# Side work of the sine MLP spread over its tiles, a later request for the projection's bank, and one scan step moved

### What is the reference?

```python
# block 1: state-space scan and a GELU MLP
h = softplus(layernorm(x) * ln1_w)
dbc = h @ W_dbc.T                      # 64 + 16 + 16 columns: delta, B, C
delta = softplus(dbc[:, :64] @ W_dt.T + b_dt)
for n in range(16):                    # 16 scan steps, each over all 512 tokens
    state_n[t] = exp(-delta * exp(A_log[n])) * state_n[t-1] + delta * h * B[:, n]
    y += state_n * C[:, n]
h = h + y + h * Dp
m = gelu(layernorm(h) * ln2_w @ W_fc.T) @ W_proj.T
x = layernorm(x + h + m)
# block 2: causal attention of 16 heads, then the two best of 8 experts
# block 3: full attention of 16 heads with LoRA weights
# block 4: sine MLP
hidden = x @ W1 + b1                   # 1024 features
q = hidden + (cos(p) * w_real + sin(p) * w_imag) * 0.1 * w_imag * sin(p + 0.1 * hidden)
x = layernorm(x + relu(q) @ W2 + b2)
```

### Which lines change?

Four edits. The side jobs of the sine MLP, which stood behind tiles 1, 2, 3, 4, 6 and 8, stand behind tiles 1 to 8 one by one; the job that reads the dbc product moves from tile 6 to tile 7. In both MLPs TensorE waits for the collecting bank at its first product (m == lag) instead of ahead of the first feature tile. Of the scan steps, 12 leaves the second exchange wait and goes to slot 0 of the second attention, where 13 moves from slot 1 to 2 and 14 from 4 to 5. Since a line of the attention holds back the scan of the last step of the exchange wait until four maxima are done, it is now step 11 whose scan comes there. The queue's moves of maxima and loads of C rows are reordered accordingly.

```diff
-SCAN_X0, SCAN_A0, SCAN_MOE, SCAN_X1, SCAN_A1 = (0,), (1, 2, 3, 4, 5, 6, 7), (8, 9, 10), (11, 12), (13, 14, 15)
-SLOT_OF = {1: 0, 2: 2, 3: 5, 4: 7, 5: 9, 6: 11, 7: 13, 13: 1, 14: 4, 15: 7}
+SCAN_X0, SCAN_A0, SCAN_MOE, SCAN_X1, SCAN_A1 = (0,), (1, 2, 3, 4, 5, 6, 7), (8, 9, 10), (11,), (12, 13, 14, 15)
+SLOT_OF = {1: 0, 2: 2, 3: 5, 4: 7, 5: 9, 6: 11, 7: 13, 12: 0, 13: 2, 14: 5, 15: 7}
...
                 c_rows(13)
                 move_m(seq, 1, 0)
+                move_m(seq, 1, 1)
                 c_rows(14)
-                move_m(seq, 1, 1)
+                move_m(seq, 1, 2)
                 c_rows(15)
-                move_m(seq, 1, 2)
                 move_m(seq, 1, 3)
...
-                acc_bank = g.wait_free(pe, seq, down)
                 for m in range(KF + lag):
+                    if m == lag:
+                        acc_bank = g.wait_free(pe, seq, down)
                     if first <= m < KF:
                         feature_out(seq, up, w_in, src, m, source)
...
-                jobs = {1: [lambda: add_product(step, seq, "proj", fsum, fsum),
-                            lambda: ln_stats(seq, LN_MLP, lambda t: fsum[:, t, :])],
-                        2: [lambda: ln_apply(seq, LN_MLP, fsum, x1, step), step.wait,
-                            lambda: ln_stats(seq, LN_IN0, lambda t: x1[:, t, :])],
-                        3: if_more(ssm_h),
-                        4: [in0_norm],
-                        6: if_more(ssm_bc),
+                jobs = {1: [lambda: add_product(step, seq, "proj", fsum, fsum)],
+                        2: [lambda: ln_stats(seq, LN_MLP, lambda t: fsum[:, t, :])],
+                        3: [lambda: ln_apply(seq, LN_MLP, fsum, x1, step), step.wait],
+                        4: [lambda: ln_stats(seq, LN_IN0, lambda t: x1[:, t, :])],
+                        5: if_more(ssm_h),
+                        6: [in0_norm],
+                        KF - 1: if_more(ssm_bc),
                         KF: if_more(ssm_z)}
```

### Where does the old version spend its time?

The page is one execution under the profiler, slowest core; times in us unless marked ns, Lnnn a source line. Parts: engine busy times, 40 slices in busy tenths (PEclk is TensorE's granted clock), DMA queues, the critical chain, the costliest instruction groups (busy, mean ns, idle before and its releaser), DMA issues.

```text
span 5550.8 us, 64945 instructions
## 1 busy us (share of the span) xinstructions
PE 4205.2 (76%) x18704; PEld 2044.5 (37%) x18704; DVE 3639.9 (66%) x6504; ACT 2171.5 (39%) x3141; POOL 1487.2 (27%) x1371
## 2 busy tenths in 40 slices
PE   1578777787777877777787777877777787777877
PEld 0233424343243433424334243433434334243443
DVE  4476676767667576775766767576775767757545
ACT  2234433243443434434343433434434344333424
POOL 5242231413213142330412313142231423314100
PEclk7689888798888988889897887988889888898988
DMA  2110211202111011211202112021111112112011
GB/s 91 52 46 18 58 50 47 56 11 56 49 51 54 21 48 45 58 46 45 60 9 58 50 47 56 11 58 47 52 52 32 51 31 58 46 45 61 4 39 39
DMA packets 134092, 250.73 MB, mean 45 GB/s; under 512 B 16112, under 2 KB 87600, under 8 KB 121152
## 3 DMA queue, kind: packets, MB, share of 16 engines
q1 hardware_dynamic: 133696, 245.97, 16.3%
HBM read 185.09 MB, written 59.24 MB: 44 GB/s over the span
## 4 chain that ended last, share of the span: by engine, by line
PE 41%; DVE 21%; issue 13%; ACT 8%; DMA 8%; SPq 4%; POOL 3%; DVEq 1%; ACTq 0%; POOLq 0%
PE ps_u L540 8%; DVE mx L1193 6%; PE ps_u L651 4%; PE ps_u L523 4%; PE ps_u L763 4%; PE ps_u L629 3%; DMA qkT<-scratch 3%; DMA qkT<-m_rows 3%; PE ps_o L523 3%; PE ps_u L729 3%; DVE state L1063 3%; PE ps_o L670 3%; ACT wide L893 2%; SPq L447 2%; DMA scratch<-wide 2%
## 5 line engine op out<-in xcount | busy, mean ns | idle before, releaser
L1193 DVE TENSOR_REDUCE mx<-ps_u 128x2 f32<-128x1024 f32 (+3 forms) x1024 | 1007.7, 1017 | 257.3 <-PE ps_u L632 124.6
L893 ACT ACTIVATE wide<-ps_u 128x1024 f32<-128x1024 f32 (+3 forms) x1024 | 849.1, 863 | 693.9 <-PE ps_u L654 379.3
L1482 POOL TENSOR_TENSOR cs<-state,c_row 128x512 f32<-128x512 f32 x480 | 620.0, 1292 | 1704.5 <-DVE state L1063 1704.5
L629 PE MATMUL ps_u<-qkT 96*128 96x512 bf16 (+3 forms) x2048 | 711.1, 430 | 329.4 <-DMA qkT<-scratch 209.7
L651 PE MATMUL ps_u<-qkT 99*128 99x512 bf16 (+3 forms) x2048 | 627.4, 386 | 154.4 <-DMA qkT<-m_rows 115.0
L1486 POOL TENSOR_TENSOR acc<-acc,cs 128x512 f32<-128x512 f32 x480 | 613.0, 1277 | 71.4 <-POOL cs L1482 65.6
L670 PE MATMUL ps_o<-wide,v_strip 128*32 128x512 f32 (+3 forms) x4096 | 496.6, 559 | 26.4 <-ACT wide L893 26.4
L819 ACT ACTIVATE decay<-ssm_xn,a_neg 128x512 f32<-128x512 f32 x512 | 346.7, 717 | 350.4 <-DVE state L1063 298.6
L629 PEld LDWEIGHTS ps_u<-qkT 96*128 96x128 bf16 x2048 | 205.8, 113 | 721.8 <-issue 265.7
L763 PE MATMUL ps_u<-w_exp,fT 128*128 128x512 f32 x832 | 400.4, 628 | 0.0
L651 PEld LDWEIGHTS ps_u<-qkT 99*128 99x128 bf16 x2048 | 198.3, 106 | 499.8 <-issue 206.8
(11 more groups left out here) (208 smaller groups left out, 6434.8 us busy)
## 6 DMA issues: line engine op xcount, KB each, us to landing
qkT<-scratch SPq DMA_DIRECT2D x384, 256.0 KB, 4.9
c_row<-c_rows SPq DMA_DIRECT2D x256, 256.0 KB, 3.3
scratch<-wide SPq DMA_DIRECT2D x128, 384.0 KB, 4.6
x_tok<-in_x SPq DMA_DIRECT2D x16, 512.0 KB, 3.5
out<-base SPq DMA_DIRECT2D x16, 512.0 KB, 3.2
qkT<-m_rows SPq DMA_DIRECT2D x384, 4.0 KB
w_exp<-in_w_exp SPq DMA_DIRECT2D x1, 2048.0 KB
w_fc<-in_w_fc SPq DMA_DIRECT2D x1, 1024.0 KB
```

What stands on the lines that cost most here:

```text
L629: mm = pe.matmul(bank[:, j, 0:n], qT[0:KQK, h, qt * P:(qt + 1) * P], kT[0:KQK, h, 0:n], start=True, stop=bool(l))
L893: act.activation(prob[i % 2][:, u, :, 0:n], bank[:, :, 0:n], ACT.Exp, scale=QK_SCALE).then_inc(g.evac["main", "act"], 1)
L1193: dve.tensor_reduce(mx[:, qt, h:h + 2], bank[:, :, 0:n], AX.X, ALU.max).then_inc(g.evac["main", "dve"], 1)
L1482: pool.tensor_tensor(dst, state[half][:], c_row[n % 2][:], ALU.mult).then_inc(state_used, 1)
```

### How long did it take before?

| what | before |
|---|---|
| time, median of 3 runs | 5535.47 us (5531.25 to 5542.85) |
| time of the profiled execution | 5552.59 us |
| its span | 5550.8 us |
| TensorE matmul busy | 4205.2 us (76%) |
| VectorE busy | 3639.9 us (66%) |
| ScalarE busy | 2171.5 us (39%) |
| GpSimd busy | 1487.2 us (27%) |
| granted TensorE clock, mean of the span | 0.857 |
| one sine MLP, first up product to the transposes for attention | 2214.22 to 2258.56 us |
| VectorE, a sine tile without idle time (2238.05 to 2240.29 us) | 2.24 us |
| a scan (L1063), mean of one half | 1.20 to 1.25 us |
| a drive product (L1055), one half | 0.69 us |

### Faster or slower?

Run time went down by 1.7%.

| | before | after |
|---|---|---|
| time, median | 5537.52 us (5531.25 to 5542.85, 4 runs) | 5440.09 us (5438.05 to 5446.62, 4 runs) |
| ratio | | 0.9826 (95% interval 0.9809 to 0.9844) |
| time of the profiled execution | 5552.59 us | 5438.78 us |
| its span | 5550.8 us | 5437.0 us |
| granted TensorE clock, mean of the span | 0.857 | 0.866 |

A forecast was written before the change was run, and what follows sets the result against it. The prediction took VectorE to pace TensorE where the change acts. Sine MLP 93 us plus bank 36 us minus scan step 37 us gave 92 us saved: 5443 us, between 5405 and 5480.

The forecast's parts named there:

- its two gains: Sine MLP: fewer TensorE waits and slow products, 93 us; projection's bank asked for two feature products later, 36 us.
- the cost: Second attention: the scan step moved in adds 2.5 us a sequence, 15 times, 37 us.
- 10 us: Sine MLP, each sequence: three TensorE waits for VectorE, 7.1 us, plus slow products after two of them, 2.9 us.
- both reasons: Exchange wait: VectorE idles 3.52 us, so removing work frees nothing; second attention's slots: TensorE already waits for VectorE's maxima.
- the 2.5 us by which the slots were to grow: Second attention's slots: added 3.7 us of work, partly taken by about 1.2 us of idle in the first slots.
- not 3.7: Second attention's slots: the moved step adds a drive and a scan, 3.7 us of work.

### Why was the prediction right in its sum, and where its steps missed?

The forecast was 5443 us, between 5405 and 5480; the kernel took 5440.09 us. The sum was near because its two gains were (93 forecast and 94 measured, 36 and 34); the cost was taken 7 to 15 us too high. One of the two gains was near by luck: in the bank's, two errors cancelled.

**The main cause is the sine MLP.** The forecast took 93 us from it. With the table of side jobs alone changed the kernel was 94 us faster (5445.15 us), and the stage went from 43.97 to 37.40 us a sequence. VectorE does the same 30 us of work in it; what changed is what stands between two tiles. TensorE needs VectorE's last operation on a tile before it goes on. The jobs of about 3.3 us behind tile 1 and behind tile 2, and the job behind tile 6 that reads TensorE's dbc product, had held it back for 1.72, 1.96 and 3.39 us. This held as predicted, the lost clock included: two of the waits were followed by groups of products that took 3.26 and 3.59 us where others took 1.99; after, the stage's granted clock is 1.00 where it was 0.92. The Trainium skill (TensorE: Matmul & The Clock Gate, Part 1, What's actually happening) says that the gate grants either half or all of the clock's pulses, 1.2 or 2.4 GHz; by that, 0.92 is a mean over both. The trace agrees: single products of this kind took 379 ns at the median in the group behind the wait of 1.72 us, where the granted clock was 1.00, and 603 to 634 ns in the group of 3.59 us, where it was 0.53.

**The dbc job.** The forecast named VectorE's 3.31 us of idle time for the dbc product as the cause of the longest wait. Moving that job alone behind tile 7 gave 66 us (5473.19 us), so the place was right. The reason given was not quite: with the other jobs spread and this one left behind tile 6, VectorE did not idle ahead of it at all, and TensorE waited 4.13 us. What costs is the job's place ahead of tile 6's last operation, by which TensorE waits for a chain that starts with its own dbc product. The chain was 0.74 us longer in that kernel, since the job began 2.66 us after the start of the product and not 1.92, and so was the wait.

**How much stays.** The forecast reckoned that VectorE needs 3.7 us a tile and TensorE 3.6 to 3.8, and that of 10 us 6.4 come back in 14 sequences and 3 in the last. In the profiles 6.9 and 2.5 us came back. The 6.4 was not added up from terms, so that it was near shows less than the direction does. TensorE's 3.7 us was right. VectorE needed 4.0 us for a tile with statistics or a norm behind it, in part because it also idled 0.15 to 0.34 us a tile for results of its own, and so TensorE still waits 0.29 or 0.30 us at three tiles. Another 1.38 us remain ahead of the down product of tile 6, since VectorE does the norm and tile 7's first half before it ends that tile, and 0.71 us ahead of the product that follows the dbc job. In the sequence shown the waits gave 4.0 us of the 6.6 and the slow products 2.6 of the 2.9 that they had cost.

**The bank.** The forecast was that two feature products fill the wait of 2.63 us, 2.4 us and 36 us in all. Alone it gave 34 us (5505.51 us), and the stage to the projection fell by 2.56 us in the kernel after. The size is right, the step is not. Only one feature product more comes ahead of the request in this MLP: its first is made earlier, and the request now stands in front of the third. And the wait shrank by 1.6 us, not by 2.4: 1.02 us of idle time remain where the loop turns back to its start. The last 1.0 us of the gain is clock, which the forecast did not count here: before, 9 of 15 sequences had slow products behind the wait (5.39 us instead of 3.69), after, none. So 0.8 us too much for the wait and 1.0 us left out for the clock cancelled: the 36 us were near by luck.

That the remaining 1.02 us belongs to the loop is read from where it is missing. The loop makes 14 passes. The gap stands ahead of the 13 that TensorE reaches by turning back (0.99 to 1.55 us), and neither ahead of the first pass nor ahead of the copy of the body that follows the loop. At the first pass, TensorE's timeline of the kernel after has:

```profile
501.01 1.88 PE L523 MATMUL ps_u<-decay,w_fc 128*128 128x512 f32 x4
503.80 1.98 PE L523 MATMUL ps_u<-decay,w_fc 128*128 128x512 f32 x4 [0.91 <-DVE base L1110]
```

There is no gap ahead of the first of these two features, and instead the rest of the bank wait, 0.91 us, ahead of the second. The releaser named in the other passes (ACT) is inferred by the profile, and in one of them it names none. That the turn of the loop makes the gap was not tested by a run.

**The scan step.** The forecast was a loss of 2.5 us a sequence, 37 us in all. It was 22 us with this part alone (5561.49 us) and 30 us in the changed kernel (5440.09 against 5410.27 us with the step put back). The direction and both reasons held. The exchange wait stayed at 12.8 to 12.9 us, as a transfer ends it: VectorE only idled longer in it, 7.85 us instead of 3.52. And the slots grew, as TensorE waits there for VectorE's maxima: these waits rose from 3.5 to 4.2 us a sequence. The term that was mis-sized is the 2.5 us by which the slots were to grow: they grew by 1.0 us with this part alone and by 1.7 in the changed kernel. VectorE's busy time in the slots rose by 3.0 us a sequence (43.6 to 46.5), not 3.7, and its idle time there fell by 1.0 us with the whole change and by 1.6 with this part alone. The 0.7 us between the two growths goes with the clock: TensorE's busy time in the slots rose from 51.5 to 52.4 us in the changed kernel and not with the part alone (51.3), and a slower TensorE leaves VectorE more idle. That is read from one execution of each.

### What carries over to other kernels?

When an engine does side jobs between the steps of a pipeline, count what stands between two steps, not the engine's total: here the total was the same and the order was worth 94 us, 66 of them from one job. A job that reads a late product of another engine belongs behind the operation which that engine waits for next, even where the idle time ahead of the job has been filled with other work. Idle time during a transfer is free room; work taken out of it into a stage that another engine waits on is a pure loss, 22 to 30 us here.

### What did the runs show of the hardware?

A wait of 2.63 us on TensorE was followed by products at the lower clock in 9 of 15 sequences, and not in the other 6, in one and the same execution. With the same wait it was 14 of 15 in the kernel with the scan step alone moved and 3 of 15 in the one with the dbc job alone moved, so the length of the wait does not decide it alone. A wait of 0.99 to 1.57 us at the same place was followed by none in the three kernels with the later bank request. Short waits can thus cost more than they last: 2.56 us a sequence were won where the wait shrank by 1.6.

Each time the loop has turned back, TensorE stands idle for 0.99 to 1.57 us ahead of its first product, hidden in the kernel before under the longer wait for the bank.
